# Second half of layer three's counts loaded on Pool's queue instead of SP's, in a four-layer graph network

## The edit

The loop over the loads becomes a function, `load_half(engine, i)`, of one half. SP calls it for the first half where its loop stood. Pool calls it for the second half, after its gathers of layer two and once that layer's sums are done. Each load waits for the same use of its buffer as before; sizes, order of use and buffers stay.

```diff
-            for i in range(2):
-                sp.wait_ge(s_kept[i], 2 * 16 * ((NW + 1 - i) // 2))
-            for n in range(2 * QUADS):
-                g, i = n // 2, n % 2
+            load_half(sp, 0)
+
+        def load_half(engine, i):
+
+            for parity in range(2):
+                engine.wait_ge(s_kept[parity], 2 * 16 * ((NW + 1 - parity) // 2))
+            cols = (SW, NW - SW)[i] * P
+            for g in range(QUADS):
                 if g > 0:
-                    sp.wait_ge(s_block_used, n - 1)
-                cols = (SW, NW - SW)[i] * P
+                    engine.wait_ge(s_block_used, 2 * g + i - 1)
                 for q in range(min(4, NW - 4 * g)):
-                    sp.dma_start(block_in[i][:, q, 0:cols], counts[2 * (4 * g + q) + i][:, 0:cols]).then_inc(s_block[i], 16)
+                    engine.dma_start(block_in[i][:, q, 0:cols], counts[2 * (4 * g + q) + i][:, 0:cols]).then_inc(s_block[i], 16)
...
             gather_rows(pool, 1)
+            pool.wait_ge(L[1].done, 1)
+            load_half(pool, 1)
             attend_pool(pool)
```

## The program it belongs to

```python
def _L2_gnn_ref(feat, weight1, weight2, src, dst):
    out_deg = clip(segment_sum(ones, src), 1.0)
    feat_n = feat * rsqrt(out_deg)[:, None]
    h_src = feat_n[src]
    copy_sum  = segment_sum(h_src, dst)
    inner_sum = segment_sum(h_src * feat_n[dst], dst)
    rst = copy_sum @ weight1 + inner_sum @ weight2
    return rst * rsqrt(clip(segment_sum(ones, dst), 1.0))[:, None]

h = maximum(_layernorm(x), 0.0); x = x + _L0_gnn_ref(h, ...)   # 8 edge types
h = maximum(_layernorm(x), 0.0); x = x + _L1_gnn_ref(h, ...)   # 16 edge types
h = maximum(_layernorm(x), 0.0); x = x + _L2_gnn_ref(h, ...)
h = maximum(_layernorm(x), 0.0); x = x + _L3_gnn_ref(h, ...)   # attention
```

## Where the time went without the edit

| | before |
|---|---|
| time, median of 3 runs | 3905.01 us (3901.29 to 3905.16) |
| profiled execution: time, span | 3894.96 us, 3893.1 us |
| busy: TensorE, VectorE, ScalarE, GpSimd | 3069.8, 2375.0, 517.0, 2538.4 us |
| chain of waits: GpSimd L562 (gather, layers one and two) | 38% of the span |
| chain of waits: GpSimd L1262 (gather, layer four) | 20% |
| chain of waits: TensorE L668 (the dense matmuls) | 2% |
| chain of waits: transfers of counts to `scratch` | 1% |
| software queue q0 (GpSimd's); hardware queue q1 (SP's) | 112.24 MB; 109.17 MB |

### Its profile

How to read it: one execution, slowest core, us unless ns; L and a number is a source line. 1 busy time by engine, 2 the same in 40 slices (tenths; PEclk the granted TensorE clock), 3 DMA queues, 4 the chain that set the end, 5 groups by cost and what they waited for, 6 DMA issues and landing times.

```text
span 3893.1 us, 92117 instructions
## 1 busy us (share of the span) xinstructions
PE 3069.8 (79%) x31646; PEld 2804.4 (72%) x31647; DVE 2375.0 (61%) x4420; ACT 517.0 (13%) x1845; POOL 2538.4 (65%) x2530
## 2 busy tenths in 40 slices
PE   4888888888887778887888876677878888888873
PEld 2788888877884778787877875446777777777772
DVE  7777777777775677777677775244344444444434
ACT  2111112112122021111121111010000000000000
POOL 1777777777771777777777773005777777777741
PEclk8889889899898888888888887786555555555555
DMA  4222222111115111111111115723222222222220
GB/s 123 47 45 46 46 46 60 43 42 48 46 42 147 34 49 41 40 41 41 40 49 41 41 40 153 276 117 132 76 72 76 75 72 76 71 77 71 76 36 22
DMA packets 247115, 264.24 MB, mean 68 GB/s; under 512 B 175712, under 2 KB 176608, under 8 KB 246800
## 3 DMA queue, kind: packets, MB, share of 16 engines
q0 software_dynamic: 80688, 112.24, 13.9%
q1 hardware_dynamic: 154342, 109.17, 9.1%
q10 hardware_dynamic: 12026, 42.13, 2.8%
HBM read 185.53 MB, written 77.77 MB: 68 GB/s over the span
## 4 chain that ended last, share of the span: by engine, by line
POOL 58%; issue 23%; PE 9%; DVE 5%; DMA 3%; SPq 1%; ACT 0%; POOLq 0%; DVEq 0%; ACTq 0%
POOL kvT L562 38%; POOL scratch L1262 20%; PE acc L668 2%; DMA scratch<-counts 1%; PE work L1028 1%; PE work L602 1%; PE work L1040 1%; PE acc L639 1%; DMA kvT<-table,stage_row 1%; PE work L630 1%; DVE scratch L873 1%; DVE scratch L1537 0%; DVE scratch L1053 0%; PE acc L1215 0%; POOL split_sums L1267 0%
## 5 line engine op out<-in xcount | busy, mean ns | idle before, releaser
L562 POOL DMA_INDIRECT kvT<-table,stage_row x1664 | 1676.0, 1007 | 617.5 <-issue 528.4
L630 PE MATMUL work<-scratch 128*128 128x128 bf16 x20800 | 1350.4, 231 | 253.8 <-ACT work L515 159.4
L630 PEld LDWEIGHTS work<-scratch 128*128 128x128 bf16 x20800 | 1311.1, 105 | 291.4 <-issue 290.4
L1262 POOL DMA_INDIRECT scratch<-table,stage_row x832 | 835.9, 1005 | 537.1 <-DMA table<-evac 269.5
L873 DVE TENSOR_SCALAR scratch<-iotas,stage_f 128x1664 bf16<-128x1664 f16 x1664 | 1041.1, 686 | 231.5 <-PE work L630 230.3
L639 PE MATMUL acc<-kvT,scratch 128*128 128x65 f32 x3328 | 496.7, 319 | 153.9 <-DVE kvT L880 131.7
L639 PEld LDWEIGHTS acc<-kvT,scratch 128*128 128x128 f32 x3328 | 481.2, 234 | 171.2 <-issue 171.1
L1215 PE MATMUL acc<-kvT,scratch 128*128 128x68 f32 x1664 | 368.7, 423 | 70.8 <-issue 70.8
L1215 PEld LDWEIGHTS acc<-kvT,scratch 128*128 128x128 f32 x1664 | 358.9, 332 | 80.1 <-issue 80.1
L1184 PE MATMUL work<-q_parts,scratch 128*128 x2496 | 322.7, 232 | 75.8 <-issue 72.3
L1184 PEld LDWEIGHTS work<-q_parts,scratch 128*128 128x128 bf16 x2496 | 259.9, 104 | 147.6 <-issue 91.7
(11 more groups left out here) (248 smaller groups left out, 1395.7 us busy)
## 6 DMA issues: line engine op xcount, KB each, us to landing
kvT<-table,stage_row POOLq DMA_INDIRECT x1664
scratch<-locals_t SPq DMA_DIRECT2D x52, 512.0 KB, 3.7
counts<-digits ACTq DMA_DIRECT2D x25, 832.0 KB
scratch<-counts SPq DMA_DIRECT2D x25, 832.0 KB, 7.8
counts<-digits ACTq DMA_DIRECT2D x25, 768.0 KB
scratch<-counts SPq DMA_DIRECT2D x25, 768.0 KB, 8.4
recs<-records SPq DMA_DIRECT2D x832, 2.0 KB
table<-evac SPq DMA_DIRECT2D x26, 512.0 KB, 2.6
```

Source lines behind the costliest of these rows:

```text
L562: pool.indirect_dma_start(ring[:, h, j, 0:D], None, table, bass.IndirectOffsetOnAxis(stage_row[h][:, j:j + 1], 0)).then_inc(lay.gathered[h ...
L630: last = nc.tensor.matmul(bank(s // 4)[:, s % 4 * P:(s % 4 + 1) * P], wide[(h * G + j) % WIDE][:, s * P:(s + 1) * P], hotb[h][:, j, :], st ...
L1262: pool.indirect_dma_start(rows3[h][:, j, :], None, table3, bass.IndirectOffsetOnAxis(stage_row[h][:, j:j + 1], 0)).then_inc(lay.gathered[h ...
```

## Expected

The dense stage was taken as bound by TensorE waiting for counts over full transfer engines (419 GB/s). Terms +4, +2.6, +2, +1.7 and +2.4 gave about +12, taken as +10: 3915 us, range 3904 to 3923.

## Measured

Change in run time: +0.29%.

| | before | after |
|---|---|---|
| time, median | 3905.01 us (3901.29 to 3910.77) | 3915.12 us (3913.55 to 3922.53) |
| ratio, 95% interval | | 1.0029 [1.0017, 1.0040] |
| profiled execution: time, span | 3894.96, 3893.1 us | 3913.55, 3911.7 us |
| dense stage | 159.74 us | 173.05 us |
| behind the stage, to the end of the span | 1337.61 us | 1337.65 us |

The account below looks back on a forecast made before the run.

Parts of the forecast that it names:

- A second queue adds no bandwidth: Layer three's dense stage: transfer engines are already full at 419 GB/s, so a second queue only decides who gets the bandwidth.
- The first matmul about 4 us late: Start of the dense stage: sharing, SP's longer queue ends last, near 2421.3 us, after TensorE's start at 2417.2: +4 us.
- An even sharing of the rate: Loads in flight on both queues in the dense stage: the two queues were expected to share the bandwidth evenly.
- The next first-half load 2.6 us later: First-half load after the start, 10.4 us long: its last 2.6 us of transfer would run at half rate, +2.6 us.
- The same overlap twice later, 2 and 1.7 us: Before 2511.9 and before 2552.7 us: a shorter overlap of the two queues' loads, about +2 and +1.7 us.
- Pool's preparation: Four second-half loads TensorE waits for: Pool preparing each transfer delays each by 0.6 us, +2.4 us.
- The sum: Dense stage: all terms together about +12 us, taken as +10 in the time; chance of slower 0.58.
- The 2 to 3 us that other engines' waits were to hide: Part of the about +12 us sum that waits on other engines may hide, some 2 to 3 us.
- The faster case: Four loads of 3.4 MB: a queue of its own cuts 1.5 us of each one's fixed part, 3899 us; faster, chance 0.10.

## Review

### Why the prediction was right

The main cause of the slower time is that the order of the loads is lost: the second half's transfers run beside the first half's, or ahead of them, at the same total rate, and delay those that TensorE needs first. The dense stage, from the last matmuls of layer two's sums to the end of layer three's matmuls with the counts, took 173.05 us instead of 159.74, 13.3 us more. Two places make up 8.3 of these.

The first is the start. TensorE's first dense matmul starts 25.4 to 25.5 us into the stage in all three profiles where second-half loads go out on another queue without order, on Pool's or on ScalarE's hardware queue, and at 21.41 us in the five where the first loads are ordered. That is 4.06 us. The second is the tenth block, the fifth group's second half, with 4.25 us; there a hold on SP's next load took most of it back, as told below. Over the fourteen blocks the delay against the kernel before is 4.1 us at the first, 5.8 at the third, 6.8 at the ninth, 11.0 at the tenth and 13.3 at the end.

A single wait that holds Pool's first four loads until SP's have landed made the stage 7.6 us shorter than with the change. Of these, 4.1 stand at the first matmul; the other 3.5 appear at later loads that the wait doesn't touch, and may be scatter. The times moved the same way: with this wait the kernel took 1.0007 times as long as before [0.9997, 1.0017], with the change alone 1.0029 times [1.0017, 1.0040].

**A second queue adds no bandwidth: right.** While the first loads run, the engines move 423 GB/s with two queues, 419 with one. Over the stage the same bytes go at 253 instead of 274 GB/s.

**The first matmul about 4 us late, because SP's longer queue ends last: right. An even sharing of the rate: wrong.** It came 4.06 us late. The profile counts packets by queue. From 2409 to 2415 us, with Pool's queue (q0) and SP's (q1) both in flight, each moved 398 packets, but Pool's moved six times the bytes (packets, MB, share of the transfer engines):

```profile
q0 software_dynamic: 398, 2.15, 85.8%
q1 hardware_dynamic: 398, 0.36, 17.4%
```

SP's are the zeros, in packets of 1024 bytes, which stand ahead of the first counts in its queue; Pool's are counts, in packets of 6144. So the second half went ahead of the first: its four transfers had landed at 2417.06 us, and from 2417.1 to 2426 us SP's queue ran alone, with 3.51 MB. On ScalarE's queue it was the same, 371 packets with 2.02 MB against SP's 366 with 0.33. The 4 us held all the same, since SP's queue ends when all the bytes are through, whatever the shares. No run put the counts ahead of the zeros on SP's queue, so what that would have saved is open.

The Trainium skill, "DMA: Bandwidth & Descriptors", section "Queues, rings and completion order", states that each transfer engine takes the queues in turn, a packet at a time. The equal counts of packets agree with that. The Trainium skill, "Trainium Kernel Development and Optimization", section "Key Constraints", says of issuing from several engines that it only saves the sequencer's time; the traces agree for bandwidth, and add what it loses: the order.

**The next first-half load 2.6 us later: too much.** It took 11.17 us in the chain against 10.36, so 0.8. The block came 1.7 us later all the same, since its load waits for the first block's use, and the first two blocks took 13.14 us on TensorE instead of 12.20. That is no more than scatter: in the kernel before, profiled again, they took 12.98.

**The same overlap twice later, 2 and 1.7 us: there, but at another load.** The load that was expected to suffer, the first half of the fifth group, didn't: with the change the ninth block had no long wait. Pool's load behind it did. It went out 6 us before SP's next one and shared its last part: 13.53 us in the chain, and 4.25 us more delay at the tenth block than at the ninth. It wasn't half the rate either. From 2533 us to the tenth block's start SP's queue moved 2.29 MB, Pool's only the last 29 packets of its load:

```profile
q1 hardware_dynamic: 375, 2.29, 97.9%
q0 software_dynamic: 29, 0.08, 3.5%
```

With SP's next load held back until Pool's had landed, Pool's took 9.78 us, and 3.73 of the 4.25 us were gone. How long the overlap lasts scatters, though: the load took 11.42 us in the kernel whose only added wait is the one on Pool's first four loads. Against that one the hold saved 1.7 us at this place. The end gave 1.0 us rather than 1.7.

**Pool's preparation, 0.6 us for each of four loads: not shown.** The prediction counted a wait of 12.35 us in the kernel before among those for second-half loads. It ended with the 52 matmuls of a first-half block, so it doesn't belong in this term:

```profile
2493.80 7.54 PE acc L668 x52
```

For the third group's second half, TensorE's release to its next matmul is 11.48 us through Pool (2485.72 to 2497.20) and 10.93 through ScalarE (2479.10 to 2490.03). But in both kernels SP's next load goes out before it has landed. Where nothing ran beside it, it took 10.7 us (both halves on Pool's queue) and 10.5 (each load waiting for the one before), against 10.4 and 10.5 through SP's queue in the two profiles of the kernel before. The first of its four transfers landed 4.7 to 4.8 us behind the release through Pool, 4.5 through ScalarE and 4.1 through SP. So Pool's start is about 0.6 us later than SP's, as predicted, but little of it is left when the whole load is in.

With ScalarE's queue in place of Pool's the stage was 166.35 us, with Pool's 173.05. Of these 6.7 us some 4.1 appear at the tenth block, where an overlap was stretched more; how far Pool's later transfers caused that, and how far it is scatter, stays open.

**The sum, +12 in the stage, +10 in the time: right, in part by luck.** 13.3 us by the profile, 10.1 by the medians; the ratio's interval is some 6.6 to 15.6 us, so it can't tell the two apart. The 2 to 3 us that other engines' waits were to hide can't be seen: the part behind the stage is equal. Two errors cancelled: the first overlap counted high by 1.8 us, the tenth block's low by 2.

**The faster case, a queue of its own cutting 1.5 us of a load's fixed part: it didn't come.** With nothing beside it the load above took 10.5 to 10.7 us through Pool's queue and 10.4 to 10.5 through SP's.

Open is Pool's own share. With both halves on Pool's queue the stage read 5.4 us longer than before, but the time didn't change (ratio 1.0000 [0.9990, 1.0010]). Some 5 of the 13.3 us lie outside the two places named, and no experiment says what share of them is Pool's. No run joined the two holds, so it isn't shown that they would add up.

### What to carry to other kernels

Where loads in a strict order of use already fill the transfer engines, as here at 419 GB/s, expect one queue in that order to serve them better than two: the second queue takes its share from the load that is needed next. Look at the rate while a load runs before splitting it over queues, and at what stands ahead of the first load in its queue: here small packets let the other queue through first. If two queues must be used, hold the second one's first loads until the first one's have landed: here the stage was then 7.6 of the 13.3 us shorter, at least 4 of them by that wait, while with such a wait at every load it was only 3.9 us shorter.

### What the runs showed that was not expected

- A wait can cost TensorE twice. After the 6.03 us wait ahead of the twelfth block its 48 matmuls took 8.30 us; after 0.91 us, in the kernel with SP's load for the sixth group held back, 5.42. The granted clock shows it. In the change it fell from 1.00 (2.4 GHz) to 0.50 (1.2 GHz) while TensorE stood idle, and was still there when the block ran; it is 1.00 again from 2564 us on (clock third from the end). In the other kernel the block began at 1.00:

```profile
2554.00:2556.00 2.00, 0.00 (x0) 0.00 (x0) 0.00 (x0) 0.00 (x0) 0.00 (x0) 1.00 1.01 422
2558.00:2560.00 2.00, 1.93 (x10) 1.18 (x12) 0.00 (x0) 0.00 (x0) 0.00 (x0) 0.50 0.09 37
2564.00:2566.00 2.00, 2.00 (x22) 1.30 (x19) 0.00 (x0) 0.00 (x0) 0.00 (x0) 1.00 0.00 0
```

```profile
2562.50:2564.50 2.00, 1.97 (x18) 1.35 (x20) 0.00 (x0) 0.00 (x0) 0.00 (x0) 1.00 0.90 273
```

- Layers one and two, untouched, end at 2395.75 us in one profile of the kernel before and at 2409.20 in another: 13.45 us, as much as the whole effect. The stage itself came out 0.72 us apart in the two.
